# First gate/up units moved ahead of the last output projections, whose PSUM copies move from VectorE to ScalarE

**Profile.** One profiled execution on the slowest core, in us unless ns is written; L12 is line 12 of the kernel. 1 busy time (PEld: TensorE's weight loads), 2 busy tenths in 40 slices (PEclk: granted clock), 3 DMA queues, 4 the chain that ended last, 5 costly groups with the idle time before them and its releaser, 6 DMA issues.

```text
span 2505.0 us, 40166 instructions; the slowest of 8 cores (2482.8 to 2505.0 us)
## 1 busy us (share of the span) xinstructions
PE 2257.3 (90%) x12184; PEld 919.5 (37%) x12184; DVE 2095.3 (84%) x2492; ACT 1541.0 (62%) x1862; POOL 4.2 (0%) x20
## 2 busy tenths in 40 slices
PE   3789999999999999999999779999999998999996
PEld 2333333333333333333322234444444444444443
DVE  7688999989999999989800179999999999999996
ACT  0446788889899999989999623333333333333332
POOL 0000000000000000000000000000000000000000
PEclk9889999999999999999999889999999999999998
DMA  7333322232232223253130053333333333333332
GB/s 189 111 77 77 71 75 86 65 93 73 81 83 79 76 74 86 81 159 96 58 102 10 9 155 91 86 90 82 84 85 91 91 89 84 87 90 85 91 82 74
DMA packets 223276, 216.04 MB, mean 86 GB/s; under 512 B 168032, under 2 KB 172128, under 8 KB 221920
## 3 DMA queue, kind: packets, MB, share of 16 engines
q1 hardware_dynamic: 222624, 213.44, 32.2%
q10 hardware_dynamic: 448, 0.03, 0.0%
HBM read 138.97 MB, written 43.25 MB: 73 GB/s over the span
## 4 chain that ended last, share of the span: by engine, by line
DVE 38%; PE 32%; issue 18%; DMA 6%; ACT 3%; DVEq 1%; SPq 1%; POOL 0%; ACTq 0%; POOLq 0%
PE ps_o L1521 8%; PE ps_o L1465 7%; PE ps_o L1523 6%; PE ps_a L1504 4%; DVE hu L1192 4%; DVE hm L1179 4%; DVE hg L1204 4%; DVE hg L1190 4%; PE ps_b L1504 4%; ACT expb L1322 3%; DMA rb<-rr_s 3%; DMA rr_s<-rr 2%; DVE hm L1184 2%; DVE g_sb L1243 2%; DVE xc L1192 1%
## 5 line engine op out<-in xcount | busy, mean ns | idle before, releaser
L1322 ACT ACTIVATE expb<-ps_a,nbias 128x1024 bf16<-128x1024 f32 x576 | 619.0, 1075 | 90.2 <-PE ps_o L1523 35.6
L1322 ACT ACTIVATE expb<-ps_b,nbias 128x1024 bf16<-128x1024 f32 (+1 forms) x576 | 591.7, 1027 | 54.1 <-PE ps_b L1504 18.8
L1521 PE MATMUL ps_o<-expb,VhX 128*128 128x512 bf16 (+3 forms) x1152 | 429.2, 373 | 22.1 <-DVE U L1043 18.4
L1523 PE MATMUL ps_o<-expb,VhX 128*128 128x512 bf16 (+3 forms) x1152 | 418.9, 366 | 0.0
L1552 PE MATMUL ps_b<-wg_sb,xqF 128*128 128x512 bf16 (+1 forms) x768 | 290.6, 379 | 85.4 <-ACT hu L1363 85.4
L1569 PE MATMUL ps_o<-wd_sb,hqT 128*128 128x512 bf16 x1408 | 310.7, 380 | 14.2 <-DMA hqT<-hq 14.2
L1555 PE MATMUL ps_b<-wu_sb,xqF 128*128 128x512 bf16 (+1 forms) x768 | 290.3, 378 | 0.0
L1552 PE MATMUL ps_a<-wg_sb,xqF 128*128 128x512 bf16 (+1 forms) x768 | 278.8, 363 | 6.9 <-ACT hu L1363 6.8
L1555 PE MATMUL ps_a<-wu_sb,xqF 128*128 128x512 bf16 (+1 forms) x768 | 278.9, 363 | 0.0
L1375 ACT ACTIVATE hu<-hg 128x1408 bf16<-128x1408 f32 x64 | 88.1, 1377 | 259.0 <-DVE hg L1207 258.8
L1504 PE MATMUL ps_a<-QT,KT 64*128 64x512 bf16 (+1 forms) x1152 | 219.6, 376 | 18.9 <-ACT expb L1322 12.0
(11 more groups left out here) (128 smaller groups left out, 3137.7 us busy)
## 6 DMA issues: line engine op xcount, KB each, us to landing
x_t<-L_attn_x SPq DMA_DIRECT2D x32, 512.0 KB, 5.3
rb<-rr_s SPq DMA_DIRECT2D x128, 128.0 KB, 4.2
xr<-L_attn_x SPq DMA_DIRECT2D x32, 512.0 KB, 4.4
out<-g_sb SPq DMA_DIRECT2D x32, 512.0 KB, 3.0
xv<-L_attn_x SPq DMA_DIRECT2D x30, 512.0 KB, 4.1
qv<-L_ffn_w_gate SPq DMA_DIRECT2D x22, 512.0 KB, 4.1
qv<-L_ffn_w_up SPq DMA_DIRECT2D x22, 512.0 KB, 4.4
qv<-L_ffn_w_down SPq DMA_DIRECT2D x16, 704.0 KB, 5.4
```

The lines of the kernel that those rows point to most:

```text
L1322: ac.activation(expb[:, e % NB, :, j0:512], simp[:, :, j0:512], AF.Exp, bias=nbias[:, s % 2, w:w + 1]).then_inc(ex_ac, 1)
L1521: pe.matmul(ao0[:, j0:512], VhX[:, k, 0:128], expb[:, e % NB, 0, j0:512], start=(k == 0), stop=(k == kvmax - 1), skip_group_check=True)
L1523: pe.matmul(ao1[:, j0:512], VhX[:, k, 64:192], expb[:, e % NB, 1, j0:512], start=(k == 0), stop=(k == kvmax - 1), skip_group_check=True).t ...
```

**Starting point.**

- Time, median of 3 runs: 2513.28 us
- Profiled execution: its time, and its slowest core's span: 2506.53 us, 2505.0 us
- Spans of the 8 cores: 2482.8 to 2505.0 us
- TensorE busy: 2257.3 us (90%)
- VectorE busy: 2095.3 us (84%)
- ScalarE busy: 1541.0 us (62%)
- All DMA: 216.04 MB, mean 86 GB/s

**Reference program.**

```
xn  = layernorm(x)                                   # no gain, no bias
# branch 1: attention, 16 heads of 64, one shared K and V, causal
xa  = layernorm(xn) * ln_g + ln_b
q   = xa @ w_q.T ; k, v = split(xa @ w_kv.T)
a   = softmax(causal(q k^T * scale)) @ v
s   = layernorm(a @ w_out.T) * lno_g + lno_b         # output projection (OP)
# branch 2: gated MLP, every operand rounded to FP4 in blocks of 16 with a scale
g   = silu(W4_down(fp4(silu(W4_gate(fp4(xn))) * W4_up(fp4(xn)))))
out = x + s * g
```

**Modification.** The last eight OP jobs and what belongs to them are taken out of the plan and written out behind it. TensorE does units 0 to 2 of tile 0 first, then the eight OP jobs, then units 3 to 5. ScalarE copies the three units, then the eight halves out of PSUM (`o_out_psum`, in place of VectorE's `evac`), with the reciprocal standard deviations between. VectorE does the first `h_scale` and then the four tiles' normalisations; then the loop goes on with `x_scale(2)`. The four stores of st_s now follow the load of xv for tile 2. The load of wd waits for the eight copies and, as before, for the last normalised tile.

```diff
@@ make_plan
+    tail = [n for n, j in enumerate(jobs) if j[0] == "OP" and j[1] >= NT - 4]
+    assert tail == list(range(len(jobs) - 8, len(jobs)))
+    pe = [it for it in pe if it[0] != "bg" or it[1] < tail[0]]
+    ve = [it for it in ve if not (it[0] == "ev" and it[1] >= tail[0])
+          and not (it[0] in ("ob", "o1", "o2") and it[1] >= NT - 4)]
+    ac = [it for it in ac if it[0] != "O" or it[1] < NT - 4]
+    spev = [it for it in spev if it[1][0] != "s" or it[1][1] < NT - 4]
@@ sync
             load_xv(2)
-
-            sp.wait_ge(bg_ve, len(jobs))
+            for gt in range(NT - 4, NT):
+                store_s(gt)
+
+            sp.wait_ge(oe_ac, 8)
             sp.wait_ge(aon_ve, 8 * NS)
             sp.wait_ge(st_ve, NT)
             sp.dma_start(out=wd_sb[:], in_=wqdT_s[:, :, :, :]).then_inc(d_wd, 16)
@@ vector: out_stats
-                ve.wait_ge(bg_ve, job_of[("OP", gt, 1)] + 1)
+                if gt < NT - 4:
+                    ve.wait_ge(bg_ve, job_of[("OP", gt, 1)] + 1)
+                else:
+                    ve.wait_ge(oe_ac, 2 * (gt - NT + 5))
@@ vector, after the plan
+            h_scale(0)
+
+            out_stats(NT - 4)
+            out_gain(NT - 4)
+            for gt in range(NT - 3, NT):
+                out_stats(gt)
+                out_ln(gt - 1)
+                out_gain(gt)
+            out_ln(NT - 1)
             for t in range(NT):
                 more = t + 2 < NT
-                h_scale(2 * t)
+                if t > 0:
+                    h_scale(2 * t)
@@ scalar, after the plan
+            def o_out_psum(gt, hf):
+
+                n = job_of[("OP", gt, hf)]
+                ac.wait_ge(bg_pe, n + 1)
+                ac.wait_ge(st_ve, gt - 1)
+                ac.activation(ot[:, gt % 2, sl(hf, 512)], bgp[:, n % 2, :],
+                              AF.Copy).then_inc(oe_ac, 1)
+
+            for i in range(3):
+                gu_out(0, i)
+            for gt in range(NT - 4, NT):
+                for hf in range(2):
+                    o_out_psum(gt, hf)
+                if gt > NT - 4:
+                    out_rs(gt - 1)
+            out_rs(NT - 1)
             ac.wait_ge(nmr_ve, 1)
             for t in range(NT):
                 more = t + 2 < NT
-                gu_out(t, 0)
                 if t > 0:
+                    gu_out(t, 0)
                     h_mag(2 * t - 1)
                 if more:
                     x_norm(t + 2)
-                gu_out(t, 1)
-                gu_out(t, 2)
+                if t > 0:
+                    gu_out(t, 1)
+                    gu_out(t, 2)
@@ tensor: bg_waits
-                if n >= 2:
+                if job[0] == "OP" and job[1] >= NT - 4:
+
+                    i = 2 * (job[1] - NT + 4) + job[2]
+                    if i < 2:
+                        pe.wait_ge(bg_ve, n - 1)
+                    else:
+                        pe.wait_ge(oe_ac, i - 1)
+                elif n >= 2:
                     pe.wait_ge(bg_ve, n - 1)
@@ tensor, after the plan
+            for i in range(3):
+                gate_up(0, i)
+            for gt in range(NT - 4, NT):
+                for hf in range(2):
+                    for p in range(PIECES["OP"]):
+                        bg(job_of[("OP", gt, hf)], p)
             for t in range(NT):
-                for i in range(6):
+                for i in range(0 if t > 0 else 3, 6):
                     gate_up(t, i)
```

More of the change, by code:

```diff
@@ L608, in build_nc @@
         st_ve = sem("st_ve")
+        oe_ac = sem("oe_ac")
         q_ve = sem("q_ve")
```

**Effect.** New time over old: 0.9945, so faster.

| | before | changed |
|---|---|---|
| Time, median of 16 runs each | 2518.79 us | 2503.34 us |
| Ratio of times, 95% interval | | 0.9945, 0.9929 to 0.9961 |
| Profiled execution: slowest core's span | 2505.0 us (core 5) | 2494.7 us (core 0) |

The ratio is worth 13.9 us of 2518.79 (9.8 to 17.9 us): a small gain, well inside 2%.

The account below looks back on a forecast made before the run. It took the join of attention and MLP as bound by waiting. h_round(0) 20.7 us early, cut by wd's load to 16.8 at h_scale(2), gave 16.3 us off 2513.28: 2497 us, range 2490 to 2506 us.

Parts of the forecast that it names:

- TensorE's gap: TensorE before the last AOn: units 0 to 2 run in its 12.23 us wait; ScalarE has copied them by 1428.
- The output tiles: VectorE after h_scale(0), from about 1429.4: four tiles at about 4.2 us, with waits, table loads and copies, end near 1452.4.
- the waits that it names beside them: At the output tiles: waits for st_ve, two more table loads and the copies, named without a total of their own.
- The first rounding of h: VectorE behind the output tiles: x_scale(2), 3.4 us, brings h_round(0) to about 1456 against 1476.73, 20.7 us early.
- The load of wd: Out near 1453, landing near 1475, ahead of hq's transpose and xv; h_scale(2) near 1481.5, 16.8 us early.
- VectorE's 9.01 us before its first product: Before the change, VectorE idles 9.01 us while ScalarE, after nmr, loads Silu's table and copies units out.
- Table loads: ScalarE among the output tiles: two more table loads; Silu's is put at 1.28 us, the two at 2.6 us.
- From the entry to the end: MLP: VectorE 94% busy, so a shift at the entry should last; 16.3 us off 2513.28, to 2497 us.
- The strongest way to no gain: MLP entry: wd's load delays transposes and xv, h_scale(2) still starts near 1498, table loads add 2.6 us: 2516 us.

**Why the prediction was right.**

The main cause, outright: the second half of the kernel, the MLP, begins earlier by about the whole gain. From VectorE's copy of the last head pair's output (U, not yet divided by its softmax sum; AOn is U so divided) to its third product of hg and hu, the first of tile 1, took 79.2 us before and 63.7 us changed, medians of the eight cores, 15.5 us less; call it the entry. From that product to the last one takes 970.9 and 971.5 us. The forecast was 16.3 us, to 2497 us, and the measured gain is 13.9 us, 9.8 to 17.9. The largest part of the 15.5 is the work pulled into VectorE's and TensorE's waiting time: units 0 to 2 and the first group of h, with the load of wd out of the way, made the entry 9.7 us shorter.

**Where the 15.5 us come from.** The runs that split it had plain copies in place of the DMA transposes of hq and xqo (rounded h and x), with an entry of 79.7 us for the kernel before. The vector nmr and the load of xv are what ScalarE needs to normalise the MLP's next tile of x.

| step | entry, us | worth, us |
|---|---|---|
| kernel before | 79.7 | |
| nmr and the load of xv moved ahead of the output tiles | 76.6 | 3.1 |
| also the eight copies on ScalarE, with the changed order of the output tiles' work on VectorE | 71.5 | 5.1 |
| also units 0 to 2 and the first group of h ahead, the load of wd issued behind the first hq and xv | 61.8 | 9.7 |

So the units and the first group of h, done while TensorE and VectorE waited for the last AOn and the first output tile, are the largest part, but little more than half of it. 3.1, 5.1 and 9.7 make 17.9; the 2.1 us that the changed kernel gives back between its second and third product (core by core 2.4) leave 15.8, against 15.5 measured in that kernel. The steps are good to under 1 us: the last AOn came 10.7 to 11.4 us after the U copy in these four runs. How the 9.7 divide between the units and the group of h was not measured. The middle step moves the copies and reorders the tiles' work at once; putting the copies alone back on VectorE made the stretch from its first product to its second 41.1 us, 4.3 more than the changed kernel's 36.8.

**TensorE's gap.** The prediction put units 0 to 2 into the 12.23 us for which TensorE waited for the last AOn, ended by 1428 us with ScalarE's copies, so that the first group of h starts right behind that AOn. It does: 0.83 us after the last AOn instruction starts. Right.

**The output tiles.** They were forecast to end at 1452.4 us, 35.0 us after the last U copy; they ended at 1459.2, 36.3 us after the changed kernel's copy. Right within 1.3 us. The forecast's terms, 6.2 us for the first group of h and four tiles at 4.2 from 1429.4, already make 1452.4: the waits that it names beside them stood in the sum at nothing, and among these tiles VectorE idled 1.9 us on core 0, enough for the 1.3. The first group of h in front of the tiles cost nothing: the first statistics start 18.2 us after the U copy, against 18.1 before (medians).

**The first rounding of h.** Forecast 20.7 us early, measured 19.4 between the slowest cores of the two profiles (59.3 us after the U copy before, 40.0 changed), short by what the output tiles took longer. In the medians it is 17.7 (57.6 and 39.9): the forecast's rows came from core 5, where all of this stood 1.7 us later than in the median.

**The load of wd.** Forecast: it goes out only behind the last output tile, the transpose of hq and xv queue behind it, and the third product comes 16.8 us early instead of 20.7. Between the slowest cores of the two profiles it came 16.3 us early (80.9 us behind the U copy at 1417.41 before, 64.6 behind that at 1422.94 changed), in the medians 15.5. Right in kind. The size was partly luck: in the medians the rounding came 3.0 us less early than forecast and the load took back 2.1 us in place of 3.9, and the two misses partly cancel. With that load issued behind them, and plain copies for the transposes, xv landed in 4.3 us and hq in 2.6, where they had taken 14.3 and 16.8 behind it (one core of each run), and the step from the second product to the third fell from 16.7 us to 12.8. This fits the Trainium skill, "DMA: Bandwidth & Descriptors", section "Queues, rings and completion order": on each DMA engine the descriptors that one issuing engine sends are taken in ring order. One detail was missed: in the changed kernel the first transpose of hq, issued at 1468.06 us on core 0, 8 us behind the load, itself took 11.04 us to issue (8.8 to 11.8 on the eight cores; 1.5 us before, where the load had landed), so that xv was not queued behind the load but asked for only at 1479.20 us. A plain copy in its place was issued in 0.52 us; why the transpose's issue took so long was not tried by itself.

**What was left out.** The prediction took VectorE's 9.01 us before its first product as one wait. It saw that ScalarE's first unit waits for nmr, and that nmr stood behind the last output tile, but gave neither this place nor that of the load of xv a price of its own. With nothing but these two moved, the wait fell from 8.73 us to 5.65 (medians) and the entry by 3.1. With the copies on ScalarE as well it was 3.81 us. The sum did not suffer, since it was worked out from where each piece would come to stand, not from the sum of causes.

**Table loads.** Two more were counted at 1.28 us each. ScalarE of the changed kernel, core 0:

```profile
1443.82 0.60 ACT L1416 ACTIVATE ot<-ps_o 128x512 f32<-128x512 f32 x1 [1.13 <-PE ps_o L1513]
1444.44 1.28 ACT L1329 ACT_TABLE_LOAD   x1
1445.73 0.29 ACT L1329 ACTIVATE olv<-omv,epsT 128x1 f32<-128x1 f32 x1
```

The load takes 1.28 us and nothing stands idle before or behind it. The Trainium skill, "ScalarE: Activation LUTs", section "What ACT_TABLE_LOAD costs", gives about 1283 ns and a drain of about 1380 ns on top; the first agrees, the second is not seen here, and the measurement decides.

**From the entry to the end.** The prediction carried 16.3 us, its 16.8 less half a microsecond for which it gives no reason, to the end unchanged, because VectorE is busy 94% of each tile. The entry's 15.5 us less the 0.6 that the rest takes longer is 14.9, inside the measured interval; the last microsecond to 13.9 can't be told from the spread. The 0.6 goes with the copies: with them back on VectorE the rest took 970.8 us, as before, and with the units put back instead 971.5. Why is open.

**The other side.** The strongest way to no gain was that the load of wd holds the transposes and xv up so far that the third product comes where it was. It holds them up, by 2.1 us in the changed kernel and 3.9 with plain copies (2.4 and 3.5 core by core), not by the 17 that this needed.

**What to carry to other kernels.**

At the join of two stages, measure from the last event that the change leaves alone to the first that repeats with the steady rhythm; a shift there lasts if the stage behind it has one saturated engine (here VectorE, 94% busy, which kept all but 0.6 of the 15.5 us). Split a wait into what each of its conditions would leave by itself before crediting the largest move: here a small vector and one load, both placed behind the output tiles, held 3.1 us that needed no reordering of the matmuls. When work moves ahead of a large transfer's issue point, look at what is now issued behind that transfer in the same queue.

**What the runs showed of the hardware that was not expected.**

The clock did not follow the filled gap in the way that seemed natural. By stretches (us, TensorE, weight load, VectorE, ScalarE and GpSimd busy, granted clock, DMA share, GB/s), core 0: first the kernel before, the 12 us behind the last U copy and the next 8, then the changed kernel alike.

```profile
1413.80:1425.80 12.00, 0.70 (x2) 0.29 (x3) 2.78 (x4) 0.00 (x0) 0.00 (x0) 0.57 0.10 23
1425.80:1433.80 8.00, 8.00 (x30) 3.27 (x29) 3.30 (x6) 0.27 (x1) 0.00 (x0) 0.79 0.01 2
```

```profile
1422.90:1434.90 12.00, 9.60 (x48) 4.54 (x48) 2.90 (x5) 4.32 (x7) 0.00 (x0) 1.00 0.25 68
1434.90:1442.90 8.00, 7.98 (x30) 3.29 (x31) 7.39 (x10) 1.79 (x3) 0.00 (x0) 0.79 0.00 0
```

With 9.60 us of matmuls in the gap the grant there stayed at 1.00 (2.4 GHz), where with 0.70 us it was 0.57, part of it at 1.2 GHz. But in the next 8 us, with the output tiles' matmuls, it was 0.79 in both, after an idle time of only 2.42 us in the changed kernel. On core 3 of the changed kernel alone, behind an idle time of 1.83 us, it stayed at 1.00:

```profile
1422.80:1430.80 8.00, 7.99 (x38) 3.63 (x39) 7.41 (x11) 2.48 (x5) 0.00 (x0) 1.00 0.00 0
```

The first tile's second half came out of PSUM 4.60 us behind the start of the last AOn there, against 6.29 on core 0; but its statistics started 6.94 and 7.06 us behind it, because VectorE was at the first group of h until then. So the clock that the filled gap kept bought almost nothing, and none of the gain is put down to it.

The end of attention, whose instructions the change leaves alone, moves more than the change is worth: its median over the cores was 1407.8 us in the profiled execution before, 1416.6 changed, and 1414.5 to 1437.0 in the six other profiles, of both orders. A difference of a few microseconds in one run's span says nothing here; the distance from that point does.
